# A second attention with its softmax along rows: scores turned after the exponential, outputs kept on chip

**Profile.** The page is one execution under the profiler, slowest core; times in us unless marked ns, Lnnn a source line. Parts: engine busy times, 40 slices in busy tenths (PEclk is TensorE's granted clock), DMA queues, the critical chain, the costliest instruction groups (busy, mean ns, idle before and its releaser), DMA issues. The chain is left out here.

```text
span 1286.0 us, 23342 instructions
## 1 busy us (share of the span) xinstructions
PE 1035.9 (81%) x5894; PEld 736.7 (57%) x5895; DVE 747.3 (58%) x2002; ACT 559.5 (44%) x1143; POOL 634.2 (49%) x965
## 2 busy tenths in 40 slices
PE   4858899973988889399999999966798179999741
PEld 2435555542755657276666666634675159999610
DVE  7656566657888989665656566501442763333344
ACT  1226688862243343266666666610222005555400
POOL 5002333344654645276666666644451156666376
PEclk9898899985989979599999999988898559999955
DMA  5775644442566647767767667448671804455544
GB/s 159 261 261 152 175 127 126 124 143 85 192 224 239 241 172 285 235 176 207 215 196 212 184 183 211 146 135 221 182 215 36 253 22 134 134 133 129 101 132 117
DMA packets 172540, 221.02 MB, mean 172 GB/s; under 512 B 25410, under 2 KB 106081, under 8 KB 172482
## 3 DMA queue, kind: packets, MB, share of 16 engines
q1 hardware_dynamic: 160722, 196.69, 49.6%
q0 software_dynamic: 6048, 16.52, 6.1%
q10 hardware_dynamic: 5712, 7.13, 1.9%
HBM read 129.86 MB, written 90.28 MB: 171 GB/s over the span
## 5 line engine op out<-in xcount | busy, mean ns | idle before, releaser
L768 DVE CUSTOM_DVE_ANT_0 a_junk<-a_sc,keep_mask_qk 128x512 bf16<-128x512 f32 (+3 forms) x512 | 231.5, 489 | 188.5 <-PE a_sc L607 177.3
L572 POOL TENSOR_SCALAR_AFFINE_SELECT a_probs<-a_probs 128x128 f32<-128x128 f32 (+1 forms) x384 | 124.1, 330 | 290.7 <-ACT a_probs L728 290.6
L728 ACT ACTIVATE a_probs<-a_st 128x512 f32<-128x512 f32 (+1 forms) x384 | 196.1, 526 | 95.2 <-PE a_st L616 91.6
L623 PE MATMUL a_ob<-a_probs,a_vals 128*32 128x512 f32 (+7 forms) x1024 | 143.9, 454 | 3.8 <-POOL a_probs L572 2.4
L1094 POOL TENSOR_TENSOR rope_rot<-rope_wqkv 128x512 f32<-128x512 f32 x64 | 93.6, 1478 | 106.4 <-DVE rope_wqkv L1166 106.3
L1719 POOL DMA_INDIRECT ex_xg<-an,ex_idc x78 | 79.2, 1015 | 59.0 <-POOL ex_idc L1716 40.7
L606 PE MATMUL a_sc<-a_ka,a_qa 128*128 128x512 f32 (+3 forms) x256 | 87.2, 351 | 21.8 <-DVE a_ka L776 19.9
L1391 PE MATMUL mx_op<-keep_ow,mx_oT 128*128 128x256 f32 x256 | 68.6, 427 | 34.0 <-POOL mx_oT L1411 32.6
L1791 DVE COPY ex_w<-keep_w 128x514 f32 x78 | 33.6, 431 | 96.0 <-ACT ex_hid L1775 93.6
L616 PE MATMUL a_st<-a_qm,a_km 128*128 128x512 f32 (+3 forms) x256 | 85.3, 335 | 0.0
L590 POOL TENSOR_TENSOR a_part<-a_part,a_probs 128x256 f32<-128x256 f32 (+1 forms) x128 | 79.6, 622 | 10.0
(11 more groups left out here) (256 smaller groups left out, 2226.9 us busy)
## 6 DMA issues: line engine op xcount, KB each, us to landing
a_qa<-qs SPq DMA_DIRECT2D x128, 128.0 KB, 3.7
ks<-rope_rot SPq DMA_DIRECT2D x56, 256.0 KB, 2.5
qs<-rope_rot SPq DMA_DIRECT2D x56, 256.0 KB, 2.5
keep_w<-in_L_ffn_re_w SPq DMA_DIRECT2D x54, 256.0 KB, 5.0
o<-a_osb SPq DMA_DIRECT2D x48, 256.0 KB, 2.7
ye<-ex_y SPq DMA_DIRECT2D x78, 128.0 KB
qs<-rope_roth SPq DMA_DIRECT2D x32, 256.0 KB, 2.5
vs<-rope_vout SPq DMA_DIRECT2D x16, 512.0 KB, 3.3
```

The source lines that it names most:

```text
L572: return pool.affine_select(out=cols, in_=cols, compare_op=ALU.is_ge, fill=0.0, base=0, pattern=[[0, cols.shape[1]], [1, P]], channel_mult ...
L623: mm = pe.matmul(ob[M * hh:M * hh + M, P * kb:S], vals[:, n % 2, kb, hq, :], probs[:, (4 * n + hq) % 8, KCOL[kb]:KCOL[kb] + KLEN[kb]], sta ...
L728: act.activation(probs[:, h % 8, lo:hi], st[:, lo:hi], ACT.Exp).then_inc(exp_done, 1)
L768: return dve.tensor_tensor_reduce(out=junk[:, JUNK[qb]:JUNK[qb] + n], in0=src, in1=c.mask_qk[:, S - n:S], scale=1.0, scalar=-3e38, op0=ALU ...
```

**Old kernel.**

| what | us |
|---|---|
| median of three runs (1280.12 to 1287.24) | 1285.86 |
| profiled execution | 1287.74 |
| its span, first to last instruction | 1286.0 |
| PE busy in the span | 1035.9 |
| DVE busy | 747.3 |
| POOL busy | 634.2 |
| ACT busy | 559.5 |

**Reference program.**

```
xn   = rmsnorm(x1)                                   # x1: tokens after the first attention
q, k, v = xn @ q_w, xn @ k_w, xn @ v_w  (+ biases)   # 16 heads of 64
q, k = rope(q), rope(k)
attn = softmax(where(causal, q k^T / 8, -inf))       # per head, 512 x 512
attn_out = (attn @ v) @ o_w + o_b + xn
an   = rmsnorm(attn_out)
out  = shared(an) + top3 of 31 experts(an) + an + attn_out
```

**Change tried.** The function `attention` becomes `attention1` for the first attention, with the same instructions in the same order, and a new `attention2`, unrolled over all 64 heads, for the second. In it the scores are made once, with queries on partitions. DVE's masked maximum keeps the masked score (`sm`) in place of writing junk. ACT takes the exponential with the negated maximum as bias and sums each row as it goes. DVE inverts the sums, POOL multiplies the probabilities by the inverse in place, PE turns them block by block, DVE and ACT copy the turned blocks out of PSUM, and PE multiplies by the values as before. The outputs stay in SBUF (`c.o2`). SP loads the high key twice, into both halves of `ka`, and the two query parts into `qa`; `km` holds the low key and zeros.

In `project2` the low part of the second half of each unit is subtracted by POOL, one unit late, with a semaphore for each half. In `mix` reloads, reciprocals and scaling are gone, PE counts whole batches, and SP loads `w1` in four parts. `w2` takes the memory of `o2` after `mix`; its loads stay in `route`.

```diff
-def attention(nc, c, t, two):
+def attention1(nc, c, t):
...
+def attention2(nc, c, t):
+    SLOTS, SM, PR, PT, VR = 8, 2, 4, 4, 3
+    TURN = 4
...
+            def load_head(h):
+                ge(sp, scored, 3 * (h - SLOTS) + 3)
+                cols = slice(32 * (h % 4), 32 * (h % 4) + 32)
+                quad_q, quad_k = t["qs2"][h // 4], t["ks2"][h // 4]
+                sl = h % SLOTS
+                for dst, src in ((ka[0:D2, sl, :], quad_k[0]), (ka[D2:P, sl, :], quad_k[0]), (km[0:D2, sl, :], quad_k[1]),
+                                 (qa[0:D2, sl, :], quad_q[0]), (qa[D2:P, sl, :], quad_q[1])):
+                    sp.dma_start(dst.bitcast(F32), interleaved(src[:, cols, :])).then_inc(loaded[sl], 16)
...
+            def normalise(h):
+                pool.wait_ge(inverted, h + 1)
+                for qb in (3, 1, 2, 0):
+                    part = probs[:, h % PR, rows(qb)]
+                    pool.tensor_scalar(part, part, inv[:, h % PR, qb:qb + 1], None, ALU.mult).then_inc(normed, 1)
...
+            def score(out, h, qb):
+                sl, n = h % SLOTS, P * qb + P
+                pe.matmul(out[:, 0:n], qa[:, sl, P * qb:n], ka[:, sl, 0:n], start=True, stop=False)
+                return pe.matmul(out[:, 0:n], qa[:, sl, P * qb:n], km[:, sl, 0:n], start=False, stop=True)
+
+            def turn(h, kb):
+                for qb in range(kb, SB):
+                    col = KCOL[kb] + P * (qb - kb)
+                    mm = pe.transpose(tp[:, col:col + P], probs[:, h % PR, JUNK[qb] + P * kb:JUNK[qb] + P * kb + P], c.ident[:, :])
+                return mm
...
+            for r in range(HEADS + TURN + 2):
+                u, p, half = r - TURN, (r - TURN - 2) // 2, r % 2
+                if head(r):
+                    pe.wait_ge(loaded[r % SLOTS], 80 * (r // SLOTS + 1))
+                    ge(pe, reduced, 3 * (r - 1) + 1)
+                    score(sc[0], r, 3).then_inc(scored, 1)
+                if head(u):
+                    pe.wait_ge(normed, 4 * u + 4)
+                    ge(pe, t_dve, 2 * (u - 1) + 1)
+                    turn(u, 0).then_inc(turned, 1)
+                if head(r):
+                    ge(pe, reduced, 3 * (r - 1) + 2)
+                    score(sc[2], r, 1).then_inc(scored, 1)
+                if head(u):
+                    ge(pe, t_dve, 2 * (u - 1) + 2)
+                    turn(u, 1)
+                    turn(u, 3).then_inc(turned, 1)
+                if head(r):
+                    ge(pe, reduced, 3 * (r - 1) + 3)
+                    score(sc[1], r, 2)
+                    score(sc[1][:, 3 * P:S], r, 0).then_inc(scored, 1)
...
+                if head(u):
+                    ge(pe, t_act, u)
+                    turn(u, 2).then_inc(turned, 1)
...
+                if head(h):
+                    act.wait_ge(negated, h + 1)
+                    ge(act, turned, 3 * (h - PR) + 3)
+                    for qb in (3, 1, 2, 0):
+                        act.activation(probs[:, h % PR, rows(qb)], sm[:, h % SM, rows(qb)], ACT.Exp, bias=neg[:, h % 2, qb:qb + 1],
+                                       accum_out=sums[:, h % PR, qb:qb + 1]).then_inc(exp_done, 1)
...
+                if head(h):
+                    dve.wait_ge(exp_done, 4 * h + 4)
+                    dve.reciprocal(inv[:, h % PR, :], sums[:, h % PR, :]).then_inc(inverted, 1)
+                if head(u):
+                    turned_copy(u, 0)
...
+        def rotated_low(eng, u, half):
+            eng.wait_ge(rot_high, 2 * u + half + 1)
+            eng.tensor_tensor(rot[:, u % ROT, half, :].bitcast(F32R), rot[:, u % ROT, half, :],
+                              roth[:, u % ROT, half, :].bitcast(F32), ALU.subtract).then_inc(rot_low[half], 1)
...
-                    pe.wait_ge(o_scaled, g + 1)
...
+            def load_experts(b):
+                lo, hi = 8 * b, min(8 * b + 8, E)
+                for k in range(DC):
+                    sp.dma_start(c.w1[:, lo:hi, FF * k:FF * k + FF],
+                                 t["L0_ffn_re_w1"][lo:hi, P * k:P * k + P, :].rearrange("e p n -> p e n")).then_inc(c.w1_in, 16)
...
```

More of the change, by code:

```diff
@@ L396, in attention @@
         mxr = a.sb("mxr", [P, 2, SB], F32R)
-        ones = a.sb("ones", [P, 32]) if two else None
-        part = a.sb("part", [P, 8, S - P]) if two else None
         osb = a.sb("osb", [P, 2, S])
-        ssb = a.sb("ssb", [P, S]) if two else None
-        sc = [a.ps("sc0"), a.ps("sc1")]
-        sc.append(sc[0] if two else a.ps("sc2"))
+        sc = [a.ps(f"sc{i}") for i in range(3)]
         mrow = a.ps("mrow")
@@ L410, in attention @@
         stored = [a.sem(f"stored{i}") for i in range(2)]
[L411 to L418, removed]
+        scored, reduced, turned, row_set, st_done, exp_done, masked = (a.sem(n) for n in (
+            "scored", "reduced", "turned", "row_set", "st_done", "exp_done", "masked"))
+        pv_done, o_copied, first_in, inverted = (a.sem(n) for n in ("pv_done", "o_copied", "first_in", "inverted"))
         block = a.stack.enter_context(nc.Block())
@@ L427, in ge, with steps @@
                 eng.wait_ge(sem, per_pass * it + const)
-        def steps(eng, step, last, end=PASSES):
+        def steps(eng, step, last):
             for s in range(8 * PEELED):
                 step(s // 8, s % 8)
-            with eng.Fori(PEELED, end) as it:
+            with eng.Fori(PEELED, PASSES) as it:
                 for r in range(8):
                     step(it, r)
-            for s in range(8 * end, last + 1):
+            for s in range(8 * PASSES, last + 1):
                 step(s // 8, s % 8)
@@ L447, in load_stacks @@
                 for r in range(4 * j, 4 * j + 4):
[L448 to L461, removed]
+                    ge(sp, st_done, it, 24, 3 * (r - 8) + 3)
@@ L486, in next_stage @@
-            def next_stage():
[L488 to L494, removed]
+            def store_quad(it, j):
+                ge(sp, o_copied, it, 2, j + 1)
+                sp.dma_start(t["o1"][2 * it + j].rearrange("h d n -> (h d) n"), osb[:, j % 2, :]).then_inc(stored[j % 2], 16)
@@ L581, in step @@
                         select(probs[:, h % 8, lo:hi].rearrange("p (b n) -> p b n", n=P)).then_inc(masked, 1)
[L582 to L588, removed]
[L589 to L591 removed]
             steps(pool, step, HEADS + 1)
[L594 to L598 removed]
+            for m in range(DC):
+                pool.wait_ge(inverted, m + 1)
+                pool.tensor_tensor(c.oT[:, 0, m, :], c.oT[:, 0, m, :], c.rT[:, 0, m, :], ALU.mult).then_inc(c.o_scaled, 1)
         @block.tensor
@@ L695, in step @@
                 if new:
-                    if two:
-                        ge(pe, reduced, it, 24, 3 * r + 1)
-                        score(sc[2][:, 0:2 * P], sl, 1, 2 * P).then_inc(scored, 1)
                     ge(pe, reduced, it, 24, 3 * r)
@@ L728, in exps @@
                     act.activation(probs[:, h % 8, lo:hi], st[:, lo:hi], ACT.Exp).then_inc(exp_done, 1)
-                if two and there(it, r + 1):
-                    split(it, r + 1)
                 if there(it, r - 2):
@@ L747, in step @@
                 p = r - 6
-                if p % (4 // OUTS) == 4 // OUTS - 1 and there(it, p):
-                    n = p // (4 // OUTS)
+                if p % 4 == 3 and there(it, p):
+                    n = p // 4
                     ge(act, pv_done, it, 8, p + 1)
-                    ge(act, stored[n % 2], it, 16 * OUTS, 16 * (n // 2))
+                    ge(act, stored[n % 2], it, 16, 16 * (n // 2))
                     act.activation(osb[:, n % 2, :], ob[:, :], ACT.Copy).then_inc(o_copied, 1)
-                    if two and n % 2 == 1:
-                        n = n // 2
-                        ge(act, s_stored[(n - 1) % 2], it, 16, 16 * ((n - 1) // 2 + 1))
-                        act.activation(ssb[:, :], sums[:, :], ACT.Copy).then_inc(s_copied, 1)
-            if two:
-                act.wait_ge(set_up, 4)
-                split(0, 0)
-            steps(act, step, HEADS + 5, PASSES - 1 if two else PASSES)
+            steps(act, step, HEADS + 5)
         @block.vector
@@ L782, in step @@
                     largest(it, r, sc[0][:, :], 3).then_inc(reduced, 1)
-                if two and there(it, r + 1):
-                    split(it, r + 1)
-                if there(it, r):
                     ge(dve, scored, it, 24, 3 * r + 2)
@@ L790, in step @@
                     largest(it, r, sc[1][:, 3 * P:S], 0).then_inc(reduced, 1)
-            if two:
-                dve.memset(km[KR:ROWS, :, :].bitcast(F32), 0.0).then_inc(rows_set, 1)
-                dve.wait_ge(rows_set, 1)
-                dve.memset(km[KR:KR + 1, :, :].bitcast(F32), 1.0).then_inc(rows_set, 2)
-                split(0, 0)
-            steps(dve, step, HEADS - 1, PASSES - 1 if two else PASSES)
-            dve.wait_ge(first_in, 16 if two else 32 * DC)
-            if two:
-                dve.reciprocal(rec[:, :], rec[:, :]).then_inc(inverted, 1)
-            else:
-                for m in range(DC):
```

(2 more changed lines are left out.)

410 lines of the change are left out of this document (189 added, 221 removed).

**Forecast.** Taken as bounds: DVE in the projection, PE in the attention, PE's waits for POOL's scaling in the mix. 1287.7 - 21 - 44 - 37 = 1185.7, less 1.8 for the median: 1185 us, range 1155 to 1245.

**Outcome.** Change in run time: -6.4%.

The changed kernel takes 1202.91 us (median of four runs, 1200.13 to 1204.76) against 1285.73 in the runs beside it: a ratio of 0.936, 95% interval 0.933 to 0.940. Predicted were 1185, with a range of 1155 to 1245. The direction and most of the size came as forecast. The 18 us of difference sit in two terms of the sum, projection and attention, each some 11 us short; the mix gained 4 more than forecast. The span fell from 1286.0 to 1201.4 us, 84.1 of these 84.6 us in the three edited stages.

A forecast was written before the change was run, and what follows sets the result against it.

The forecast's parts named there:

- POOL's price: Attention: POOL's four multiplications by a column take 3.35 us a head, between 2.0 and 5.5.
- the upper bound beside it: Attention: POOL's multiplications cost at most 5.5 us a head, with a fixed part of 0.55 each, from 0.753 for 78 columns.
- Anything under 4 is hidden: Attention: POOL's multiplications, if under 4 us a head, do not lengthen the period; four buffers of probabilities cover their delay.
- The 0.4 allowed for changes of work: Attention: PE's allowance per head for five more changes of work, each behind a wait; 0.4 us, between 0.2 and 0.7.
- POOL becomes the bound: Rival, chance 0.1: in the attention POOL's multiplications take 5.5 us a head and set the period; total 1268 us.
- 4.15 was forecast: Attention: period of 4.15 us a head, as PE at 4.03 and DVE at 4.0 hand work over through single buffers.
- The end: Attention, after the last score: the last head's remaining work takes some 18 us in place of 24.2, so -6.
- PE is next; with 0.8 us of waits I take 47.5: Projection: PE, 46.7 us busy, bounds a full batch once DVE is relieved; 47.5 us a batch, -6.3 three times.
- The last batch: Projection, the batch with nothing to prepare: falls from 43.6 to PE's 41.3 plus 0.5 us, so -1.8.
- The 2 us for the small weights: Mix: small weights that release POOL's bias queue beside the expert weights in the first 14 us; +2 (0 to +8).
- DVE held by POOL: Rival, chance 0.06: in the attention negation and reciprocal each lose 0.49 us to POOL, DVE needs 5.0 a head; 1236 us.
- the tiny ones don't: Argument against DVE held by POOL: tiny DVE operations took 0.170 us in the projection, where POOL was over half busy.

The follow-up runs named there:

- the two runs that lighten POOL: Changed kernel with POOL multiplying only the 128-column block, the rest unnormalised: 1167.82 us; changed kernel with ACT multiplying that block, POOL the other three: 1167.69 us.

**Why the prediction was partly right.**

**Attention, -33.4 for -44.** The step that failed is POOL's price: 3.35 a head, "the in-place addition's rate over 1280 columns", measured 4.24. In the measured split 1280 columns make 3.2 and the fixed part of four instructions 4 x 0.26 = 1.04. The prediction had no term for that fixed part, although the upper bound beside it had used one of 0.55. The addition was the wrong model besides: in the trace of before, POOL's additions of 128, 256, 384 and 512 columns take 0.458, 0.786, 1.005 and 1.262 us with their fixed parts, 3.51 together. The other 0.7 us is what this multiplication costs above the additions. The only row of before that hinted at it was the 0.753 us for 78 columns, from which the prediction had its upper bound.

"Anything under 4 is hidden" then decided, and on the wrong side: the bound was to be PE at 4.03, and PE's own sum is 3.70, as the two runs that lighten POOL show. The 0.4 allowed for changes of work were nearly nothing: scores, values and transposes alone, at the prediction's terms, are 3.63. So the rival "POOL becomes the bound" has the right mechanism, with a price between the two I had weighed. That the total came so near is partly luck, because two errors cancelled in part: 4.15 was forecast and 4.25 came, but with POOL at 3.35 it would have been 3.70, and some 35 us less in all (an estimate from the two runs that lighten POOL).

Term by term, in the stage's own time: the first score comes 3.9 us sooner (predicted 3.6). From first to last score it is 262.4 us (predicted 257.7, -29.7 instead of -34.4). The end stays at 24.4 us where 18 were predicted: exponentials, multiplications, turns and values were priced for the last head alone, but POOL had four heads to go, 4 x 4.24 = 17 us.

DVE at 3.53 busy a head is below the 4.0 predicted, PE's clock is at 1.00 in the stretch shown, and the five loads a head stay below the period: these three steps hold. The second load of the high key is hidden, as predicted; its alternative, a copy by POOL, costs 48 us, because it falls on the engine that is the bound.

**Projection, -9.9 for -21.** The step that failed is "PE is next; with 0.8 us of waits I take 47.5". PE is next: units follow at 4.8 us, PE's own pace. But nearly all did so before, too (the last unit of a full batch took 6.1); a DVE that is full on average did not hold every unit. The full batches take 50.3, 52.8 and 49.9 us, with PE busy 47.4, 47.6 and 45.9. Its busy time is near the 46.7 of the sum; the term that was mis-sized is the waits, 3.0, 5.2 and 4.0 us instead of 0.8 (7.1 in the third batch before).

Most of them sit at the change of batches. The step from a batch's last unit to the next batch's first takes 10.5 to 11.1 us, which is only 1.7 to 2.3 less than the 12.8 of before. In it PE is busy 7.5 to 8.1 us, at a granted clock of 0.78 to 0.84, and waits 3.0 us once for DVE's norm of the next batch, the end of a chain over several engines; the granted clock is 0.71 in the stretch 411 to 420, at and behind one of these waits. Three batches at 51.0 instead of 47.5 are the 10.5 us missed. The last batch was right: 51.8 to 49.8 with its drain.

**Mix, -40.8 for -37.** Reloads, scalings and their waits went as predicted. PE's busy time fell by 13 us instead of 6, as the clock rose to 0.97 instead of 0.91 (110.2 us at 0.86 are 97.7 at 0.97). The 2 us for the small weights agree in size with PE's 2.3 us of wait for DVE in the row above, but not in their reason, the expert weights beside them: with these loads moved behind the mix the wait is 2.8 us, and POOL's wait for the bias ahead of it 19.1 us instead of 18.6. What holds the bias up stays open.

**DVE held by POOL**, a rival with a chance of 0.06, exists in small: the negation takes 0.411 us in the mean beside a full POOL and 0.170 beside an idle one, the reciprocal 0.173 and 0.174. The mean mixes two kinds. Some half of the negations take 0.17 us, and the others about 0.59 (as at 642.66), up to the end of POOL's instruction. A busy POOL alone does not decide it: in the run where POOL doubles the high key it is busy 174.3 of 180 us, and the negation takes 0.170. DVE's slack swallows the difference here. The Trainium skill, SBUF — State Buffer, section Terms, says that the loser of the port pair shared by DVE and POOL blocks for the whole instruction; the rows of the last section agree with it for some operations, so "the tiny ones don't" was too broad.

**What to carry to other kernels.**

Price an operation that the trace doesn't show with a fixed part per instruction, not by columns alone: four instructions of 128 to 512 columns were a quarter fixed part. The row of another operation, here an addition for a multiplication by a column, is a guess even at the same size. Take an engine's floor from the starts of its instructions in a stretch where nothing holds it, not from its busy time in a stage where another engine does. Relieving an engine that is full on average shortens only the stretches in which the others were waiting for it; look for the chain that stays, here at the change of batches.

**What the runs showed of the hardware.**

POOL's price depends on the operation more than on the number of inputs. A multiplication of one tensor takes 2.5 ns a column, by a column of scalars or by a constant, and 512 columns take 1.54 us from start to start. The multiplication of two tensors of that size in the mix of the kernel before was cheaper, 1.33 us in the mean:

```profile
L1411 POOL TENSOR_TENSOR mx_oT<-mx_oT,mx_rT 128x512 f32<-128x512 f32 x32 | 42.0, 1327 | 59.2 <-DMA mx_rT<-r 59.2
```

A select over one tensor of 256 columns took 0.407 us, where this multiplication takes 0.90 from start to start; a conversion of 64x512 took 0.605 us in all. The Trainium skill, GPSIMD Engine Reference, section Engine selection, calls one-input work there roughly line-rate. The select and the conversion are nearer to that, the multiplication isn't.

DVE's small operations can end with POOL's instruction. Two rows of DVE and two of POOL in the projection of the changed kernel:

```profile
401.72 1.04 DVE L833 TENSOR_TENSOR p_r<-p_r 128x4 f32<-128x4 f32 x1
402.80 1.22 DVE L835 TENSOR_TENSOR p_r<-p_r 128x4 f32<-128x4 f32 x1
```

```profile
401.01 1.73 POOL L1107 TENSOR_TENSOR rope_rot<-rope_wqkv 128x512 f32<-128x512 f32 x1
402.71 1.29 POOL L894 TENSOR_TENSOR rope_rot<-rope_rot,rope_roth 128x512 fp32r<-128x512 f32 x1
```

The first ends at 402.76, with POOL's first (402.74); the second at 404.02, with POOL's second (404.00). The same two lines take 0.16 us where POOL is idle. They belong to the next batch's norms, which end in the wait of PE at each change of batches; how much of that wait is theirs is not shown.
